# Two post-norm layers on eight cores: another merge order of each engine's chains, another PSUM bank plan, and idle TensorE matmuls in other places

## The chip, the cores and the metric

The kernel runs on all 8 cores of one Trainium2 chip, one program with data of its own on each core. No core waits for another. The metric is the device time of the slowest core in microseconds (us); "before" was run three times.

## What is computed

The reference applies two layers to x of shape (2, 2048, 256), each made of an attention-like part and an FFN-like part, with a layer norm after each residual sum:

```python
x = layernorm(x + L0_attn(x)); x = layernorm(x + L0_ffn(x))
x = layernorm(x + L1_attn(x)); x = layernorm(x + L1_ffn(x))
# L0_attn: q,k,v = rms(x) @ w_qkv.T; q,k = rms(q), rms(k)
#   y = sigmoid(q) * cumsum(exp(k)*v) / cumsum(exp(k));  x + (u * silu(g)) @ w_out.T, [u,g] = y @ w_swiglu.T
# L0_ffn:  x @ W_base + b + shared low-rank + top-2 of 6 low-rank experts (softmax router)
# L1_attn: proj = x @ in_w.T; 4-tap causal conv; silu; dt = softplus(...); s = decay*s + dt*B*X (scan over time)
#   (C*s + D*X) * sigmoid(x @ gate_w.T) @ out_w.T
# L1_ffn:  shared SwiGLU of width 352 + top-2 of 8 experts of width 176 (softmax router, renormalised)
```

The cumulative sums and the scan run along the 2048 tokens, so each core goes over the sequence from its start.

## The kernel before, in words

**Tiles and stages.** A core holds one sequence up to its last tile of 128 tokens and hands in four tiles that it owns. The first attention is done in eight *pieces* of 256 tokens (`PIECES_A`, A0 to A7 here). The first layer's FFN part, the second FFN-like part and the recurrence are done in six *units* (`UNITS`, unit 0 to 5; units 0, 1, 4 and 5 of 256 tokens, units 2 and 3 of 512). What follows for the owned tiles is done in two *groups*, of three tiles and of one. Activations and weights are split in a high and a low fp16 part (`Wh`, `Wl`, `yTh`, `yTl`, `hTh`, `hTl`), and each product is three matmuls (`mm3`, L682 to L685). The weights come in 13 pieces by DMA (`chain_w` on SyncE, L656); ScalarE makes the high part of each in two halves (L965), VectorE the low part (L1315).

**Chains.** Each engine's program is written as up to seven Python generators: `chain_a(0)` and `chain_a(1)` for the even and the odd pieces (letters A and B in the order), `chain_h` for the hidden tiles of both FFNs (H), `chain_b(0)` and `chain_b(1)` for the even and the odd units (L and R), `chain_t` for the groups (T), `chain_w` for the weights (W). A chain yields after each step. The function `merged` takes one step of the chain that the next letter of `ORDER[engine]` names. So an engine's instruction order is a string: 427 steps for TensorE, 445 for ScalarE, 594 for VectorE, 130 for GpSimd, 54 for SyncE. Within a chain the order is fixed; engines run their steps in order, and semaphores join them.

**Banks.** TensorE writes its results to PSUM. Banks 0 and 1 gather the down projections of an FFN. Banks 2 to 7 go to all other results by the string `BANKS`, one digit for each claim. `claim` waits until the reader of the bank's last tile is done (`released`), then takes the next digit.

**Chain A, a piece.** ScalarE squares the tokens (L980), GpSimd forms the root (L1587, L1590), VectorE scales (L1349), TensorE transposes (L706, fp32). ScalarE and VectorE make `aTh` and `aTl` (L985, L1353), then come the qkv projections and the sums of squares (L751), a logarithm and exponentials on ScalarE (L1004 to L1024), VectorE's scans (L1378, L1380), the product on GpSimd (L1595), and `yTh` (ScalarE, L1030) and `yTl` (GpSimd, L1598). The first hidden matmul of unit 0 (`bank<-yTh,Wh`) waits for these two of piece 0, and for weight pieces 2 and 3.

**Hidden tiles.** TensorE forms g and u, ScalarE takes Silu of g (L1049), VectorE multiplies with u (L1400), ScalarE makes `hTh` (L1058), GpSimd `hTl` (L1607), TensorE adds the down projection two tiles later.

**Units.** The tokens are normed, split in halves, and turned by transposing DMAs from SyncE (L646). The low-rank product and the router follow, then a second norm, a second pair of transposing DMAs, the input projections, four convolution taps (L1117, L1447), Silu (L1123), dt (L883, L894), the decays (L1144) and the scans (L1492).

**Function tables.** ScalarE needs one table set for Exp and Ln and another for Silu and Tanh. `table` (L954) loads a set (L957, `ACT_TABLE_LOAD`) where the last one loaded was the other. It stands behind the step's waits.

**Idle matmuls.** `keep_awake(dst, passes)` (L687) multiplies zeros, 512 columns in each pass (L690), into a bank just claimed and not yet written. There are 60 passes: 11 and 6 in piece 0, 20 ahead of the first hidden tile, 8 ahead of unit 2's dt product for the decays, 11 ahead of unit 3's dt and 4 behind it.

## Time and profile before

| what | value |
|---|---|
| median of three runs (lowest, highest) | 381.49 us (379.32, 381.82) |
| span of the profiled execution, slowest core | 378.0 us |
| spans of the other cores | 373.3 to 377.7 us |
| TensorE, VectorE, ScalarE, GpSimd busy in the span | 338.7, 300.3, 277.6, 117.8 us |
| instructions in the profile | 7092 |

The times are device time of a whole execution. The span goes from the first to the last instruction of the profiled one, and no time of a whole execution is given for that one; the median is 3.5 us above its span. TensorE's busy time is modelled, since matmuls overlap: one of 256 columns is shown with 0.27 us, and the next starts 0.11 us later.

### The profile page before, as it was taken

The page shows a single profiled execution, that of the slowest core. Times are in us where ns is not written, and L with a number is a line of the kernel's source. Part 1 is how long each engine was busy: PE and PEld are TensorE (multiplying, and loading weights), DVE is VectorE, ACT ScalarE, POOL GpSimd, SP SyncE. Part 2 cuts the span into 40 slices and gives each one's busy share as a digit, 9 for nine tenths or more (in the row PEclk, how much of TensorE's full clock was granted, in tenths as well). Part 3 has the DMA queues.
Part 4 walks back from the last instruction along what each step waited for, and adds up shares of the span by engine and source line. Part 5 has one row for each costly group of instructions (what it writes and reads, how often), then busy time and mean ns, then how long its engine had stood idle before and what let it go on. Part 6 is the DMA issues. An engine that isn't in the chain of part 4 may idle for free.

```text
span 378.0 us, 7092 instructions; the slowest of 8 cores (373.3 to 378.0 us)
## 1 busy us (share of the span) xinstructions
PE 338.7 (90%) x2508; PEld 234.4 (62%) x2508; DVE 300.3 (79%) x802; ACT 277.6 (73%) x526; POOL 117.8 (31%) x160
## 2 busy tenths in 40 slices
PE   0988979889989999999999898978878999999884
PEld 0575768777576566556785674645646656567772
DVE  2789789896779976867799999987877977887643
ACT  3689889887878889676469759757763989865451
POOL 2003424525212454533412143121352131225233
PEclk9999999999999999999999999989998999999999
DMA  6991096400200033020042003002002010000100
GB/s 146 318 309 40 24 307 234 127 2 2 44 14 2 0 84 112 3 56 2 2 87 53 2 2 56 0 3 56 2 0 56 3 28 2 3 0 2 40 7 14
DMA packets 24427, 21.17 MB, mean 56 GB/s; under 512 B 17816, under 2 KB 22680, under 8 KB 23880
## 3 DMA queue, kind: packets, MB, share of 16 engines
q1 hardware_dynamic: 24392, 20.72, 20.0%
q8 instruction: 20, 0.33, 0.4%
q14 instruction: 15, 0.12, 0.1%
HBM read 15.99 MB, written 0.52 MB: 44 GB/s over the span
## 4 chain that ended last, share of the span: by engine, by line
PE 34%; DVE 22%; ACT 21%; issue 10%; DMA 6%; POOL 4%; SPq 2%; POOLq 0%; ACTq 0%; DVEq 0%
PE bank L683 10%; PE bank L685 8%; PE bank L684 8%; ACT L957 6%; DVE X L1447 6%; DMA xa<-in_x_dram 3%; POOL hTl L1607 3%; ACT hTh L1058 2%; SPq L646 2%; DVE sg L1400 2%; PE bank L751 2%; DVE bn L1219 2%; ACT Wh L965 2%; ACT sg L1049 2%; DMA X<-in_wpack_dram 2%
## 5 line engine op out<-in xcount | busy, mean ns | idle before, releaser
L1607 POOL TENSOR_TENSOR hTl<-sg,hTh 128x256 f16<-128x256 f32 (+5 forms) x76 | 62.3, 822 | 168.0 <-ACT hTh L1058 167.7
L957 ACT ACT_TABLE_LOAD x50 | 64.2, 1283 | 3.0 <-DVE prob L1264 1.5
L683 PE MATMUL bank<-yTh,Wh 128*128 128x256 f16 (+1 forms) x192 | 59.9, 312 | 2.9 <-DVE sg L1400 1.5
L684 PE MATMUL bank<-yTl,Wh 128*128 128x256 f16 (+1 forms) x192 | 59.7, 311 | 0.0
L685 PE MATMUL bank<-yTh,Wl 128*128 128x256 f16 (+1 forms) x192 | 59.7, 311 | 0.0
L683 PE MATMUL bank<-Wh,hTh 128*128 128x256 f16 (+1 forms) x184 | 50.7, 276 | 6.3 <-POOL hTl L1607 5.1
L1049 ACT ACTIVATE sg<-bank 128x256 f32<-128x256 f32 (+5 forms) x76 | 32.1, 425 | 26.2 <-PE bank L685 13.8
L685 PE MATMUL bank<-Wh,hTl 128*128 128x256 f16 (+1 forms) x184 | 50.4, 274 | 0.0
L684 PE MATMUL bank<-Wl,hTh 128*128 128x256 f16 (+1 forms) x184 | 50.3, 273 | 0.0
L1400 DVE SCALAR_TENSOR_TENSOR sg<-bank,sg 128x256 f32<-128x256 f32 (+5 forms) x76 | 35.3, 471 | 14.2 <-ACT sg L1049 6.8
L1447 DVE SCALAR_TENSOR_TENSOR X<-pj,sm,X 128x256 f32<-128x256 f32 (+1 forms) x72 | 43.2, 613 | 2.8 <-ACT X L1117 1.8
L1058 ACT ACTIVATE hTh<-sg 128x256 f16<-128x256 f32 (+5 forms) x76 | 34.3, 454 | 10.4 <-DVE sg L1400 5.0
L683 PE MATMUL bank<-drive,Wh 128*128 128x384 f16 (+4 forms) x128 | 32.3, 273 | 0.3 <-DVE logit L1254 0.2
L685 PE MATMUL bank<-drive,Wl 128*128 128x384 f16 (+4 forms) x128 | 32.2, 272 | 0.0
L684 PE MATMUL bank<-drive,Wh 128*128 128x384 f16 (+4 forms) x128 | 32.2, 272 | 0.0
L683 PEld LDWEIGHTS bank<-Wh,hTh 128*128 128x128 f16 (+1 forms) x184 | 17.9, 97 | 20.5 <-POOL hTl L1607 9.6
L683 PEld LDWEIGHTS bank<-yTh,Wh 128*128 128x128 f16 x192 | 19.0, 99 | 15.8 <-issue 5.8
L683 PE MATMUL bank<-aTh,Wh 128*128 128x256 f16 x96 | 26.2, 273 | 0.4 <-DVE aTl L1353 0.4
L685 PE MATMUL bank<-aTh,Wl 128*128 128x256 f16 x96 | 26.2, 273 | 0.0
L684 PE MATMUL bank<-aTl,Wh 128*128 128x256 f16 x96 | 26.2, 273 | 0.0
L685 PEld LDWEIGHTS bank<-yTh,Wl 128*128 128x128 f16 x192 | 19.0, 99 | 9.2
L1492 DVE TENSOR_TENSOR_SCAN drive<-pj,carry,drive 128x256 f32<-128x256 f32 (+1 forms) x24 | 23.4, 977 | 0.5
(180 smaller groups left out, 829.5 us busy)
## 6 DMA issues: line engine op xcount, KB each, us to landing
xa<-in_x_dram SPq DMA_DIRECT2D x8, 256.0 KB, 6.3
drive<-in_wpack_dram SPq DMA_DIRECT2D x2, 1024.0 KB, 9.1
mine_y<-in_wpack_dram SPq DMA_DIRECT2D x1, 1024.0 KB, 12.7
pj<-in_wpack_dram SPq DMA_DIRECT2D x1, 1024.0 KB, 11.0
tok<-in_x_dram SPq DMA_DIRECT2D x4, 256.0 KB, 6.0
tok<-in_x_dram SPq DMA_DIRECT2D x2, 512.0 KB, 6.1
X<-in_wpack_dram SPq DMA_DIRECT2D x1, 1014.0 KB, 12.1
pj<-in_wpack_dram SPq DMA_DIRECT2D x1, 896.0 KB, 5.6
```

The costliest lines, as they stand in the source:

```text
L646: sp.dma_start_transpose(x_turned(to, u), half_of(s, u, part)).then_inc(xT_in[s].sem, 16)
L683: pe.matmul(dst, lhs[0], rhs[0], start=first, stop=False, skip_group_check=True)
L684: pe.matmul(dst, lhs[0], rhs[1], start=False, stop=False, skip_group_check=True)
L685: return pe.matmul(dst, lhs[1], rhs[0], start=False, stop=last, skip_group_check=True)
L751: mm = pe.matmul(dst[:, q * AN:(q + 1) * AN], ones[:].to_broadcast([P, P]), kqv[:, slots.start + k, cols], start=k == 0, stop=k == KD - 1)
L957: act.preload_act_table_set(functions)
L1049: act.activation(place[0:m], g[0:m, 0:cols], ACT.Silu, scale=IWS).then_inc(silu_ok, 1)
L1058: act.activation(hTh[0:m, n % HR, 0:cols], sg_of(which, u, i)[0][0:m], ACT.Copy).then_inc(h_hi, 1)
L1400: dve.scalar_tensor_tensor(out=h, in0=hidden_bank(which, u, i, "u")[0:m, 0:cols], scalar=IWS, in1=h, op0=ALU.mult, op1=ALU.mult).then_inc( ...
L1447: ins = dve.scalar_tensor_tensor(out=v, in0=pj[s][:, j, k:k + n], scalar=smc("conv_w", j * DCONV + k, 1), in1=v, op0=ALU.mult, op1=ALU.add)
L1492: dve.tensor_tensor_scan(f, pj[s][:, j, HIST:HIST + n], f, carry1[:, j:j + 1], ALU.mult, ALU.add).then_inc(scan_ok[s].sem, 1)
L1607: pool.tensor_tensor(hTl[0:m, n % HR, 0:cols], sg_of(which, u, i)[0][0:m], hTh[0:m, n % HR, 0:cols], ALU.subtract).then_inc(h_lo, 1)
```

## The change

All of `ORDER` and `BANKS` is written anew. The letters of each chain are as many as before, so each chain's steps and their order stay. Steps change places among chains, on average by 1.0 place on TensorE, 2.0 on ScalarE, 2.8 on VectorE, 0.4 on GpSimd and 0.8 on SyncE. `AWAKE` says at which claims idle matmuls run, and `claim` issues them; the calls in the chains go, and 20 passes stand ahead of TensorE's first step, behind the wait for `zero`. That makes 70 passes. On ScalarE `table` stands ahead of the step's waits in all of its places (some are shown, the others are alike). The steps of which the prediction speaks, by their place in the order, before and after:

| engine | step | before | after |
|---|---|---|---|
| TensorE | transposes of piece 0 (of piece 1) | 1 (0) | 0 (3) |
| TensorE | transposes of piece 6 | 154 | 177 |
| TensorE | low-rank product of unit 0 (of unit 1) | 72 (108) | 69 (118) |
| ScalarE | token halves of unit 0 (of unit 1) | 82 (117) | 74 (124) |
| VectorE | router logits of unit 1 | 125 | 138 |
| VectorE | last half of weight piece 12 | 79 | 119 |
| VectorE | third scan of unit 2 | 334 | 348 |
| SyncE | tokens of piece 6 (of piece 7) | 32 (31) | 26 (30) |

```diff
 ORDER = {
-    "PE": ("BAAAAAAAAABBBBBBBBHHAHHHHHHAAAAAAAAHBHHHHHHHHHHHHHBBBHHHHHHBBHHHHBBBHHHHLAHLHHLHHHHHHAAAAHLALHHALAAH"
-           "HHHBHBLLRBBBRLBBBBHLHHHHHRRHLRHHHRHLHLHHHHHRRRRHHHHHHHAHHHHHHRHHHRLHLRHHLLLHLHHHLLHHHAABAAAAAABBBBBB"
...
+    "PE": ("AAABAAAAAABBBBBBBBHHHAHHHAAAAHHAAAAHHHHHHHBHHHHHHBBHBHHBHHHBHHHHHHHBHLBLBHHHHHALHLHHHHAALHAHAHALAAAH"
+           "HHHBHLLLBLBBBBHBBBRHRHHRHHRLHRHHRHLHLHHHHHHRRRHHHHHHHHRHHHHHRHHLHRLHLHRHLHLHLAHHHLLHHBAAAAAAAABBBBBL"
...
-    "ACT": ("BAWWBWWAWWAAWWAAAAWBBWWABABWBAAWBHWAHHHHWHBBAAHBBAAAWHHWBHHWWHHWHHAHBWAAHAHHWWHBAWLHWHHWWHBLBHABLHHH"
...
-    "DVE": ("WBAWWWWAWWBWWAAAAAAAAWWBWBBBABWHBBHBAWWWHWBAHAAWAHAWHAAHBWHWAWLLLHWWHHLWLWHAWHWWLBLLLBLLBLAHBHLLBBBB"
-            "LLHLLLRRRLLLRALBLRBHAAALARRRLRAHARARRRRRLBLLBHLLLLBHLRRRLLBLBBBBRLLLHRRRHLRLRLLLLHHLLRLLRLLARRLLHLRR"
...
-    "SP": ("WBAWWWWWWAWLBWWWRAWWBWLLLLRRRRRBALLLLLRLRRRLLRRRLLRRTT"),
+    "ACT": ("ABWWAWWWABWAWWAABABWWBABAAWBAABWHHAWHWHAHWAHBBHAABBAHHWHBHWHHWHHWHAWAAHBHHLBHHWAHHWAHLHBLBWBHAHWHLHW"
...
+    "DVE": ("WAWWBAWWWBWWWAAAAAAAAWBBWBBBABBHAWHWWHBWWWAAAHBHAABHAHWHAWAWLLLHLHWLHWWHWLLLLLLHLLBALBBLLLLAHBBHWHBB"
+           "BLWRRLRLLWLABLAAHWBWRLLRLALLAHLLLAALABRRRRRHRRLRRLRLRRBRBBLBBLRBHLLHRRRBHRLLLRLLHLHLLLLLRRLLHLLLHRRL"
...
+    "SP": "WBAWWWWWWAWLRBWWWBAWLLWWLLARRLBRRRLLLLRLRRRLLRRRLLRRTT",
...
-BANKS = ("2345672345672345672345675234652374652365235232325357462354623673567573423424565732465732645732645736"
...
+BANKS = ("23456724735632475362475273645273465273527527527572546375263752342673524753245656754632463472563476"
...
+AWAKE = {('A', 0, 'T', 0): 2, ('A', 0, 'qkv', 0): 7, ('H', 0, 0, 0, 'g'): 26, ('B', 2, 'dt', 0, 1): 10,
+         ('B', 3, 'dtp', 0, 0): 2, ('B', 5, 'h112', 0, 0): 2, ('H', 1, 1, 3, 'cw'): 1}
 class Signal:
@@ -699,7 +703,9 @@
                 if old:
                     signal, n = released(old)
                     pe.wait_ge(signal, n)
-                return bank[banks.take(tile)]
+                dst = bank[banks.take(tile)]
+                keep_awake(dst, AWAKE.get(tile, 0))
+                return dst
...
@@ -723,9 +729,6 @@
                 pe.wait_ge(ident_in_ok, 16)
                 for c, h, _, _ in a_pieces(s):
                     dst = claim(("A", h, "T", 0))
-                    if h == 0:
-                        pe.wait_ge(zero_ok, 1)
-                        keep_awake(dst, 11)
                     pe.wait_ge(a_normed[s].sem, a_normed[s].at(c, 1))
                     for k in range(KD):
                         mm = turn(dst[:, k * AN:(k + 1) * AN], lambda t: xa[:, tiles.start + t, :], AT, k)
@@ -734,8 +737,6 @@
                     for g in range(3):
                         dst = claim(("A", h, "qkv", g))
                         if g == 0:
-                            if h == 0:
-                                keep_awake(dst, 6)
                             weights("qkv", c == 0)
                             pe.wait_ge(aT_lo[s].sem, aT_lo[s].at(c, 1))
                         for j in range(2):
@@ -786,8 +787,6 @@
                             dst = claim(("H", which, u, i, kind))
                             m = rows_of(which, i) + (E1 if which and i == 0 and kind == "g" else 0)
                             if i == 0 and kind == "g":
-                                if f == 0:
-                                    keep_awake(dst, 20)
                                 weights("eu" if which else "swi", u == 0)
                                 if which:
                                     pe.wait_ge(t_xT_lo.sem, t_xT_lo.at(u, 4))
@@ -876,8 +875,6 @@
                         yield
 
                     dst = claim(("B", u, "dtp", 0, 0))
-                    if u == 3:
-                        keep_awake(dst, 11)
                     pe.wait_ge(X_ok[s].sem, X_ok[s].at(c, CT))
                     for j in range(CT):
                         mm = pe.matmul(dst[Q * j:Q * (j + 1), 0:n], dt_wide[:, j, :], X[s][:, j, 0:n], start=True, stop=True)
@@ -885,8 +882,6 @@
                     yield
                     for pair in range(0, CT, 2):
                         dsts = [claim(("B", u, "dt", 0, j)) for j in (pair, pair + 1)]
-                        if pair == 0 and u in (2, 3):
-                            keep_awake(dsts[0], 8 if u == 2 else 4)
                         if pair == 0:
                             pe.wait_ge(dt_ok[s].sem, dt_ok[s].at(c, 1))
                         for j, dst in enumerate(dsts, pair):
@@ -944,6 +939,8 @@
                     spread(dst, parts[TS], tiles).then_inc(t_full, 1)
                     yield
 
+            pe.wait_ge(zero_ok, 1)
+            keep_awake(bank[0], 20)
             merged(ORDER["PE"], {"A": chain_a(0), "B": chain_a(1), "H": chain_h(), "L": chain_b(0), "R": chain_b(1), "T": chain_t()})
@@ -965,8 +962,8 @@
                         act.activation(Wh[:, a + at:a + at + m], stage[:, at:at + m], ACT.Copy, scale=WS).then_inc(piece_hi, 1)
                         yield
                     if j == 1:
+                        table(EXP_LN)
                         act.wait_ge(consts_in, 64)
-                        table(EXP_LN)
                         act.activation(negA[:], smc("A_log"), ACT.Exp).then_inc(prep_a, 1)
                         yield
 
@@ -995,32 +992,32 @@
                         act.wait_ge(y_lo[s].sem, y_lo[s].at(c - 1, 1))
                     act.activation(kqv[:, QS, cols], pair(a_bank(h, "qkv", 1)), ACT.Square, scale=IWS).then_inc(sq_in[s].sem, 1)
                     yield
+                    table(EXP_LN)
                     act.wait_ge(a_full[s].sem, a_full[s].at(c, FIRST["sumsq", 0]))
                     act.wait_ge(filled_ok, 1)
-                    table(EXP_LN)
                     if c:
                         act.wait_ge(y_ok[s].sem, y_ok[s].at(c - 1, 1))
                     root = kqv[:, VS, cols]
                     act.activation(root, pair(a_bank(h, "sumsq", 0)), ACT.Ln, bias=eps[:, 0, 0:1],
                                    scale=1.0 / D).then_inc(ms_ok[s].sem, 1)
                     yield
+                    table(EXP_LN)
                     act.wait_ge(ms_ok[s].sem, ms_ok[s].at(c, 1))
-                    table(EXP_LN)
                     act.activation(root, root, ACT.Exp, scale=-0.5).then_inc(rqk_ok[s].sem, 1)
                     yield
...
```

## Rows read from the trace of the kernel before

**Rows 1.** The page: its span and the engines' busy time.

```profile
span 378.0 us, 7092 instructions; the slowest of 8 cores (373.3 to 378.0 us)
...
PE 338.7 (90%) x2508; PEld 234.4 (62%) x2508; DVE 300.3 (79%) x802; ACT 277.6 (73%) x526; POOL 117.8 (31%) x160
```

**Rows 2.** Busy time by stage: from:to, length, each engine, clock, DMA.

```profile
40.00:200.00 160.00, 152.62 (x1113) 109.25 (x1111) 130.05 (x323) 126.75 (x229) 58.91 (x70) 1.00 0.24 67
200.00:300.00 100.00, 87.87 (x614) 58.33 (x612) 87.89 (x248) 71.60 (x131) 28.39 (x37) 0.97 0.09 18
```

**Rows 3.** The page: the chain that ended last, by engine and line.

```profile
PE 34%; DVE 22%; ACT 21%; issue 10%; DMA 6%; POOL 4%; SPq 2%; POOLq 0%; ACTq 0%; DVEq 0%
PE bank L683 10%; PE bank L685 8%; PE bank L684 8%; ACT L957 6%; DVE X L1447 6%; DMA xa<-in_x_dram 3%; POOL hTl L1607 3%; ACT hTh L1058 2%; SPq L646 2%; DVE sg L1400 2%; PE bank L751 2%; DVE bn L1219 2%; ACT Wh L965 2%; ACT sg L1049 2%; DMA X<-in_wpack_dram 2%
```

**Rows 4.** Timeline of TensorE, start: start us, us, what.

```profile
13.22 0.60 PE L706 MATMUL bank<-ident,xa 128*128 128x128 f32 x4
...
15.32 0.27 PE L683 MATMUL bank<-aTh,Wh 128*128 128x256 f16 x1 [0.20 <-DVE aTl L1353]
...
33.83 0.27 PE L683 MATMUL bank<-yTh,Wh 128*128 128x256 f16 x1 [1.41 <-POOL yTl L1598]
```

**Rows 5.** The chain in order of time, start: start us, us, what.

```profile
9.65 3.73 PE bank L690 x11
```

**Rows 6.** Timeline of ScalarE, VectorE, GpSimd and SyncE, start.

```profile
6.00 0.71 SPq L666 DMA_DIRECT2D mine_y<-in_wpack_dram  x1
...
7.17 0.42 ACT L980 ACTIVATE aTh<-xa 128x256 f16<-128x256 f32 x1 [0.54 <-DMA xa<-in_x_dram]
...
9.28 0.61 DVE L1349 TENSOR_SCALAR xa<-xa,a_stat 128x256 f32<-128x256 f32 x2 [0.87 <-POOL a_stat L1590]
...
12.01 1.02 DVE L1315 SCALAR_TENSOR_TENSOR Wl<-X,Wh 128x384 f16<-128x384 f32 x2 [1.18 <-ACT Wh L965]
...
21.18 0.69 ACT L1004 ACTIVATE kqv<-bank,eps 128x512 f32<-128x512 f32 x1 [0.55 <-PE bank L751]
...
28.76 0.67 ACT L1004 ACTIVATE kqv<-bank,eps 128x512 f32<-128x512 f32 x1
...
30.03 1.57 POOL L1595 TENSOR_TENSOR kqv<-kqv 128x512 f32<-128x512 f32 x1 [20.78 <-ACT kqv L1024]
```

**Rows 7.** DMA issues of weight piece 3: KB, us to landing.

```profile
mine_y<-in_wpack_dram SPq DMA_DIRECT2D x1, 1024.0 KB, 12.7
```

**Rows 8.** The chain in order of time, 244 to 300 us.

```profile
256.73 0.87 PE bank L690 x4
```

**Rows 9.** Busy time of the two stretches with half the clock.

```profile
251.20:254.60 3.40, 3.40 (x19) 2.42 (x17) 2.32 (x10) 1.61 (x4) 1.56 (x3) 0.50 0.00 0
285.30:288.70 3.40, 3.40 (x18) 2.65 (x17) 1.62 (x3) 0.56 (x1) 0.00 (x0) 0.50 0.47 95
```

**Rows 10.** Groups by line, ScalarE: count, busy us, mean ns, idle before.

```profile
L957 ACT ACT_TABLE_LOAD x50 | 64.2, 1283 | 3.0 <-DVE prob L1264 1.5 <-POOL hTl L1607 0.2 <-PE bank L685 0.2
```

**Rows 11.** Timeline of ScalarE, 142 to 146 us.

```profile
142.51 1.28 ACT L957 ACT_TABLE_LOAD   x1
143.80 0.47 ACT L1144 ACTIVATE pj<-bank,negA 128x256 f32<-128x256 f32 x1
...
145.22 0.42 ACT L980 ACTIVATE aTh<-xa 128x256 f16<-128x256 f32 x1 [0.67 <-DMA xa<-in_x_dram]
```

**Rows 12.** Timeline of TensorE and SyncE, 104 to 187 us.

```profile
105.51 0.29 PE L683 MATMUL bank<-xTh,Wh 128*118 128x256 f16 x1 [1.08 <-DMA xTl<-X]
...
136.26 1.26 SPq L646 DMA_TRANSPOSE xTl<-X  x1
...
140.04 0.27 PE L683 MATMUL bank<-xTh,Wh 128*128 128x256 f16 x1
...
186.73 0.27 PE L683 MATMUL bank<-aTh,Wh 128*128 128x256 f16 x1
```

**Rows 13.** DMA issues around 136.3 us: us to landing.

```profile
xTl<-X SPq DMA_TRANSPOSE x1, 2.5
```

50 lines of the change are left out of this document (25 added, 25 removed).

## The prediction, made before the change was timed

> **What bounds the kernel now.** I read the page's span and busy lines first, then busy time by stage, then the chain that ended last, and then the timelines at the places where the change moves something. The profiled execution spans 378.0 us on the slowest core, and the fastest has 373.3 [rows 1], so one core speaks for all. The three times have their median at 381.49 us, 3.5 us above that span. I carry these 3.5 us as what lies around the span, and make the sum on the span. What a measurement of this kernel can tell from no change is about 1%, 3.8 us.
>
> TensorE is busy for 338.7 us of 378.0, VectorE for 300.3, ScalarE for 277.6 [rows 1]. The stages say where that matters. From 40 to 200 us TensorE is busy for 152.6 of 160 us: all its matmuls have to pass, and any microsecond by which this stretch begins earlier is a microsecond at its end. From 200 to 300 us it is busy for 87.9 of 100 with a clock of 0.97, and VectorE has the same 87.9: there the two wait for each other in turn [rows 2]. The chain that ended last agrees: 34% TensorE, 22% VectorE, 21% ScalarE, no line over 10% [rows 3]. No single wait can bring much; the useful questions are how early the full stretch begins, and what is on the chain only because of the order.
>
> **The first 34 us, the largest term.** Before, chain B goes first on TensorE: piece 1 is transposed at 8.56 us, then 11 idle matmuls run, and only at 13.22 us come the transposes of piece 0, which all later work needs. The chain shows these 11 as 3.73 us on it [rows 4, 5]. The first of them start 0.43 us apart (512 columns at the lower level), the last 0.22, so they pay for waking the clock. Now 20 idle matmuls start as soon as zero is set, at about 1 us; at eight of 0.43 us and twelve of 0.22 that is 6.1 us, over by 7.2 us, before any data is there. And piece 0 goes first. Its squares can't start earlier than before: ScalarE took them at 7.17 us, having waited for their transfer, and VectorE scaled the piece, as soon as GpSimd had its root, from 9.28 to 9.89 [rows 6]. The transposes then run at 10.0 to 10.6 us, the ScalarE copy (0.60) to 11.2, the VectorE remainder (0.69) to 11.9. The last half of the qkv weights then is what comes last: VectorE made it from 12.01 to 13.03, behind a wait for ScalarE's half of it [rows 6]. Projections start at 13.2 us where they started at 15.32: 2.1 us earlier.
>
> Not all of that survives the next stage. ScalarE has the conversion of weight piece 3 ahead of piece 0's logarithm, and that piece lands at 6.00 + 12.7 = 18.7 us; with about 1.05 us for the conversion the logarithm starts at 19.8 where it started at 21.18, a gain of 1.4 [rows 6, 7]. From there to the denominator of piece 0 the steps are the old ones. Between its logarithm and its exponential ScalarE then took piece 1's logarithm (28.76, with 0.52 us to the next start); now that stands ahead of both, where ScalarE had time. So GpSimd's product, which began at 30.03, begins 1.4 + 0.5 = 1.9 us earlier, and with it the yTh copy, the remainder and the first hidden matmul: 31.9 instead of 33.83 us [rows 4, 6]. The 26 idle matmuls claimed ahead of it, instead of 20, are 5.6 us at 0.217; they begin when the sums of piece 1 end, near 27.9 before and near 26.1 now, so they are over at 31.7 and just fit. **Term: -2.0 us.** Its bounds: 0, if the 26 or a weight piece hold the first hidden matmul; -3.7, the idle matmuls on the chain. I take 2.0, since that is where the conversions nearest by let it come.
>
> **Idle matmuls elsewhere.** In all there are 70 for 60. Behind the first hidden tile stood 23: 8 ahead of unit 2's decays, 11 and 4 in unit 3. Now 15 stand there: 10, 2, 2 and 1. The four of unit 3 are on the chain for 0.87 us, because the wait for dt had already ended [rows 8]; they go. The ten filled time in which TensorE waited and I cost them at nothing; if that cover is gone they cost 10 x 0.22 = 2.2 us. **Term: -0.9 us**, bounds -0.9 and +2.2. What the fillers are for shows too: TensorE ran at 0.50, its 1.2 GHz level, from 251.2 to 254.6 and from 285.3 to 288.7 us, 3.4 us each, so each costs 1.7 us at most [rows 9]. The second lies behind the output projection's wait for GpSimd, and the new order leaves that wait bare as well: unchanged. The first lies behind a wait of 2.11 us of unit 3's dt product; now that has 2 idle matmuls instead of 11, but three of unit 2's scan steps, 2.8 us by their durations, now stand behind unit 3's taps on VectorE instead of ahead. I take zero, bounds -1.7 and +1.7. The Trainium skill says in "TensorE: Matmul & The Clock Gate" (What's actually happening) that the throttled state is the default and activity releases it. By that rule fewer idle matmuls in front of unit 3 speak against this change; by the rows it is the length of the wait that decides, and that shrinks.
>
> **Table loads.** Counting the switches between the two function sets along ScalarE's order gives 50 before (the trace has 50) and 48 after: three pairs go (unit 1's router exponential among the hidden Silus, unit 2's last decays, unit 4's router joined to unit 3's last decay), two loads come when unit 3's decays are split otherwise and two when unit 5's are. Two at 1.283 us are 2.6 us. Moving the load ahead of its wait can give at most the idle time ahead of the loads, and that is 3.0 us in all 50: the waits were nearly always over when the load began [rows 10]. So ScalarE can get back 5.6 us. The chain has L957 for 5.7% of 378.0, 21.5 us of the 64.2 [rows 3, 10], one third, so a third of it counts. **Term: -1.9 us**, bounds 0 and -5.6. Under "What ACT_TABLE_LOAD costs" the Trainium skill's page "ScalarE: Activation LUTs" adds a drain of about 1380 ns to each load; by that the two loads would be worth 5.3 us and, by the same third, the term would be 2.8 us. The trace doesn't agree: behind the load at 142.51 the next instruction starts at 143.80 [rows 11].
>
> **The transfers of pieces 6 and 7.** They stood on SyncE behind unit 1's second pair of transposing DMAs, so they were issued only at 138.2 us. ScalarE waited 0.67 us for them, and took up its other work [rows 11]. Now piece 6 is asked for ahead of unit 1's first pair, piece 7 ahead of its second. What is late next is ScalarE itself. **Term: -0.7 us**, bounds 0 and -0.7.
>
> **The rest of the re-merge** moves steps by few places: mean 1.0 place on TensorE, 2.0 on ScalarE, 2.8 on VectorE. All matmuls, activations and VectorE operations stay, with their shapes. Weight pieces 10 to 12, which only the last FFN needs, go back by up to 40 places on VectorE; unit 0 comes forward by 3 to 16 places, and unit 1 goes back. Piece 6's transposes go back by 23 places, to about 177 us; their remainder then ends near 182.6, and TensorE wanted it at 186.73 [rows 12], so that has 4 us of cover. The bank plan costs nothing by itself: a claim waits only where the reader of that bank is late, and those readers move with the order. **Term: 0**, with +5.2 us (below) on one side and on the other a third of the 12.1 us for which TensorE is idle from 200 to 300 us, -4.0 [rows 2].
>
> Sum: 2.0 + 0.9 + 1.9 + 0.7 = 5.5 us. 378.0 - 5.5 = 372.5 us of span, and with the 3.5 us around it **376.0 us**.
>
> **Rivals.** (a) Only the start counts: loads and transfers were hidden by VectorE, and the chain's shares are only one of several chains of nearly equal length. Then 381.49 - 2.0 = 379.5 us. For it speaks that no line has over 10% of the chain; against it that ScalarE's loads stand on the chain in every stage. (b) The order also closes a third of TensorE's idle time from 200 to 300 us: 376.0 - 4.0 = 372.0 us. For it speaks that ScalarE is idle there for 28.4 of 100 us [rows 2] while the others wait in turn, which is order and not work; against it that unit 3 and the tail of unit 4 keep nearly their old order. (c) **Slower: unit 1 comes too late.** Its first product on TensorE goes from step 108 to 118, behind all of piece 5's projections and its sums, from 105.51 to about 112.0 us in old times, 6.5 us later, and its router on VectorE goes back by 13 steps. Its input projections began at 140.04 on data that landed at 136.26 + 2.5 = 138.8 us [rows 12, 13]: a cover of 1.3 us. If VectorE doesn't make up for the delay, TensorE stands still in its fullest stretch for 6.5 - 1.3 = 5.2 us. The gains in the middle then vanish under it and only the start is kept: 381.49 + 5.2 - 2.0 = 384.7 us, and with a clock fall in that hole (1.7) 386.4. It decides from a delay of 1.3 us on. Against it: at the start of unit 1's second norm VectorE's old and new order have the same steps behind them.
>
> **How the numbers follow.** Forecast 376.0: 0.44. (a): 0.25. (b): 0.16. (c): 0.15. 1% faster is below 377.7 us, 1% slower above 385.3. The forecast's case is below 377.7 in three of four, (b) wholly, (a) in one of eight: 0.33 + 0.16 + 0.03 = 0.52, and I say 0.54. (c) is above 385.3 in two of three, and what I haven't thought of is added: 0.11. The rest, 0.35, is within 1%. The range takes in (b) with 1 us more and (c) as priced without the clock: 371 to 385 us. The forecast's own is 373 to 379.
>
> **What would show it.** The first hidden matmul (yTh, Wh) at 31.8 us and the first projection at 13.2; 48 loads on L957's successor with more idle time behind them than ahead; no line of idle matmuls on the chain after 35 us; piece 6's squares without a wait for DMA; TensorE's busy share of 40 to 200 us unchanged and that of 200 to 300 us above 88%. The forecast is wrong if the first hidden matmul isn't earlier by 1 us, if TensorE waits for unit 1's transposed tokens near 140 us, or if there are more than two falls of the clock.

## The result, and the profile after

| | before | after |
|---|---|---|
| median of four runs each, us | 380.59 | 370.22 |
| lowest and highest, us | 379.32, 381.82 | 369.37, 370.80 |
| after / before, 95% interval | | 0.9739 (0.9715 to 0.9764) |
| span of the profiled execution, slowest core (the others), us | 378.0 (373.3 to 377.7) | 368.8 (364.3 to 367.1) |

The change takes 2.6% off, about 10 us. The forecast was 376.0, with a range from 371: the sign was right, the gain forecast was half of what came, and the time lies 0.8 us below the range. In some executions the cores of a die show a lower clock and take some per cent longer; ratios and intervals leave these out, some medians below take them in, and e1 has only two executions without them.

One thing has to be set right first. `table` is not ahead of all of its step's waits: in the hidden tiles' Silu (L1043) it stands ahead of the wait for room (`h_lo`), and still behind the wait for TensorE's g tile:

```python
act.wait_ge(hidden_in, hidden_full[which, u, i, "g"])
...
table(SILU_TANH)
if free > 0:
    act.wait_ge(h_lo, free)
```

The page of the kernel after, with its span, its busy time and its chain (answering to [rows 1, 3]):

```profile
span 368.8 us, 7087 instructions; the slowest of 8 cores (364.3 to 368.8 us)
PE 338.9 (92%) x2518; PEld 235.5 (64%) x2518; DVE 299.6 (81%) x802; ACT 274.9 (75%) x524; POOL 122.7 (33%) x160
...
PE 48%; DVE 21%; DMA 10%; ACT 8%; issue 7%; POOL 5%; SPq 0%; POOLq 0%; DVEq 0%; ACTq 0%
PE bank L687 15%; PE bank L689 13%; PE bank L688 13%; DMA pj<-in_wpack_dram 6%; DVE bn L1216 3%; DMA xTl<-X 3%; DVE X L1444 2%; DVE tok L1210 2%; POOL stat L1572 2%; DVE drive L1489 2%; DVE sg L1397 2%; DVE Wl L1312 2%; DVE tok L1229 2%; PE
```

TensorE is busy for as long as before (338.9 against 338.7 us), idle matmuls included. So the 9.2 us of span are idle time of TensorE: 378.0 - 338.7 = 39.3 us before, 368.8 - 338.9 = 29.9 after. ScalarE's share of the chain fell from 21% to 8%. By stretches of time, first after, then the two stretches of before that [rows 2] don't have (columns as there):

```profile
0.00:40.00 40.00, 34.32 (x205) 22.70 (x206) 27.55 (x62) 28.35 (x51) 7.27 (x13) 0.96 0.65 199
40.00:200.00 160.00, 157.60 (x1142) 112.37 (x1140) 137.08 (x348) 129.92 (x238) 63.38 (x72) 1.00 0.23 67
200.00:300.00 100.00, 85.22 (x633) 58.21 (x631) 88.24 (x257) 72.03 (x137) 31.47 (x41) 0.97 0.09 19
300.00:368.80 68.80, 61.77 (x545) 42.22 (x543) 46.75 (x138) 44.59 (x101) 20.59 (x35) 0.99 0.04 10
```

```profile
0.00:40.00 40.00, 27.97 (x179) 19.50 (x180) 28.21 (x64) 28.53 (x53) 6.42 (x13) 1.00 0.66 192
...
300.00:378.00 78.00, 70.20 (x609) 47.28 (x607) 54.18 (x170) 50.71 (x116) 24.05 (x40) 1.00 0.04 12
```

TensorE's idle time goes from 12.0 to 5.7 us up to 40 us (the idle matmuls of the start are part of that), from 7.4 to 2.4 between 40 and 200, from 12.1 to 14.8 between 200 and 300, and from 7.8 to 7.0 behind. The stretch that the prediction took for full gave 5 us. From 200 to 300 us this count shows no gain, but its two windows don't hold the same steps: unit 4 starts at 206.0 us before and at 199.2 after. Counted by steps (table below), TensorE goes from unit 4 to the eighth tile of unit 5 in 59.0 us instead of 61.9. The start, on TensorE (start us, us, what; core 1):

```profile
0.93 7.01 PE L694 MATMUL bank<-zero 128*128 128x512 f16 x22 [0.93 <-DVE zero L1544]
9.69 0.65 PE L712 MATMUL bank<-ident,xa 128*128 128x128 f32 x4 [1.75 <-DVE xa L1346]
10.18 1.69 PE L694 MATMUL bank<-zero 128*128 128x512 f16 x7
12.69 0.28 PE L687 MATMUL bank<-aTh,Wh 128*128 128x256 f16 x1 [0.82 <-DVE Wl L1312]
...
32.49 0.37 PE L687 MATMUL bank<-yTh,Wh 128*128 128x256 f16 x1 [2.18 <-POOL yTl L1595]
```

and the same first hidden matmul on core 0:

```profile
31.93 0.27 PE L687 MATMUL bank<-yTh,Wh 128*128 128x256 f16 x1 [1.20 <-POOL yTl L1595]
```

The 20 idle matmuls and the two of the next claim are over at 7.94 us, ahead of all data. Projections start at 12.69 us where they started at 15.32 [rows 4], the first hidden matmul at 31.93 where it started at 33.83. On core 1 the clock fell just there; that is one of its three stretches at the lower level (0.50, 1.2 GHz), the last two as on four of the other cores, up to 3 us earlier there (from:to, length, engines, clock):

```profile
32.40:35.80 3.40, 3.31 (x16) 2.40 (x17) 2.88 (x6) 2.43 (x3) 1.55 (x2) 0.50 0.00 0
```

```profile
223.60:227.00 3.40, 3.06 (x9) 1.31 (x10) 2.91 (x5) 2.04 (x4) 1.46 (x2) 0.50 0.00 0
244.10:247.50 3.40, 3.09 (x15) 2.22 (x16) 3.20 (x11) 1.03 (x3) 1.56 (x3) 0.51 0.00 0
```

Core 1 is the slowest by 1.7 us, and 3.4 us at half the clock cost it up to 1.7. The group of table loads (count, busy us, mean ns, idle before):

```profile
L954 ACT ACT_TABLE_LOAD x48 | 61.6, 1283 | 6.9 <-PE bank L689 6.1
```

Two loads fewer, as counted. But 6.9 us of idle time stand ahead of them even now, where [rows 10] had 3.0 for loads *behind* their waits. 6.1 of the 6.9 end at TensorE: they are the waits for g tiles, which stand ahead of the load in every version of the kernel. Even so they were the first sign that the new order's switches stand in other places than the old one's.

**Where the lead is made.** One step's first matmul can be found in every trace, since each chain keeps its order. The table gives its start in us, median of the eight cores. "Unit 1" is the first hidden tile of unit 1 in the first FFN (each unit likewise), "tile 8" the second product (u) of the eighth, "last" the last down projection of the second FFN. It holds most of the experiments too. Each row is one execution: e9, e10, e11, e18 and the kernel after are the same program up to 57 us, and at unit 0's tile 8 they lie 0.7 us apart (53.1 to 53.8), so a single difference below 1 us tells little.

| kernel | first projection | unit 0 | unit 0, tile 8 | unit 1 | unit 2 | unit 3 | unit 4 | unit 5, tile 8 | last |
|---|---|---|---|---|---|---|---|---|---|
| before | 14.8 | 33.3 | 56.6 | 62.0 | 94.3 | 144.4 | 206.0 | 267.9 | 369.9 |
| e1 loads ahead | 15.3 | 33.8 | 56.9 | 63.0 | 95.2 | 145.5 | 207.1 | 268.3 | 369.7 |
| e3 order alone | 13.3 | 32.9 | 55.0 | 60.4 | 90.6 | 138.7 | 203.3 | 263.1 | 369.5 |
| e5 order, idle plan | 13.3 | 32.6 | 54.3 | 59.6 | 89.7 | 137.8 | 202.8 | 263.7 | 369.5 |
| e13 ahead to 198 | 13.3 | 32.2 | 53.7 | 59.2 | 88.3 | 136.2 | 199.8 | 260.6 | 365.6 |
| e14 ahead from 198 | 13.3 | 32.1 | 53.7 | 59.0 | 89.1 | 137.2 | 202.3 | 261.8 | 364.0 |
| e9 new to 57 | 13.2 | 32.3 | 53.8 | 62.0 | 94.8 | 145.0 | 207.2 | 269.5 | 370.7 |
| e17 e9, one step moved | 12.9 | 31.7 | 53.3 | 57.9 | 92.4 | 142.6 | 204.6 | 267.1 | 370.4 |
| e18 new to 95 | 12.7 | 31.6 | 53.1 | 58.4 | 87.6 | 141.1 | 203.2 | 265.5 | 367.9 |
| e10 new to 134 | 12.9 | 31.7 | 53.2 | 58.6 | 87.9 | 138.1 | 199.8 | 262.1 | 364.0 |
| e11 new to 198 | 13.0 | 31.8 | 53.5 | 59.0 | 88.1 | 136.0 | 199.0 | 261.2 | 364.2 |
| e15 old to 57 | 13.3 | 32.2 | 55.5 | 61.0 | 89.5 | 137.4 | 201.2 | 259.9 | 362.5 |
| after | 12.9 | 31.9 | 53.4 | 58.8 | 87.9 | 135.8 | 199.2 | 258.2 | 360.4 |

The kernel after leads before by 3.2 us at unit 1, by 8.6 at unit 3, by 6.8 at unit 4, by 9.7 at unit 5's eighth tile, and by 9.5 at the end.

### The profile page after: what moved, and what is told of

The parts are those of the page before. It is cut to its first block, busy times and chain, and to the rows that moved or that the text cites. A ratio compares the mean times of both kernels' runs of the same rounds, so it can differ in the third digit from the quotient of the medians.

```text
span 368.8 us, 7087 instructions; the slowest of 8 cores (364.3 to 368.8 us)
## 1 busy us (share of the span) xinstructions
PE 338.9 (92%) x2518; PEld 235.5 (64%) x2518; DVE 299.6 (81%) x802; ACT 274.9 (75%) x524; POOL 122.7 (33%) x160
## 4 chain that ended last, share of the span: by engine, by line
PE 48%; DVE 21%; DMA 10%; ACT 8%; issue 7%; POOL 5%; SPq 0%; POOLq 0%; DVEq 0%; ACTq 0%
PE bank L687 15%; PE bank L689 13%; PE bank L688 13%; DMA pj<-in_wpack_dram 6%; DVE bn L1216 3%; DMA xTl<-X 3%; DVE X L1444 2%; DVE tok L1210 2%; POOL stat L1572 2%; DVE drive L1489 2%; DVE sg L1397 2%; DVE Wl L1312 2%; DVE tok L1229 2%; PE bank L752 1%; DMA xa<-in_x_dram 1%
## 5 line engine op out<-in xcount | busy, mean ns | idle before, releaser
L1604 POOL TENSOR_TENSOR hTl<-sg,hTh 128x256 f16<-128x256 f32 (+5 forms) x76 | 63.9, 842 | 147.8 <-ACT hTh L1055 147.5
L954 ACT ACT_TABLE_LOAD x48 | 61.6, 1283 | 6.9 <-PE bank L689 6.1
L687 PE MATMUL bank<-yTh,Wh 128*128 128x256 f16 (+1 forms) x192 | 60.7, 316 | 3.8 <-POOL yTl L1595 2.2
L688 PE MATMUL bank<-yTl,Wh 128*128 128x256 f16 (+1 forms) x192 | 60.5, 315 | 0.0
L1046 ACT ACTIVATE sg<-bank 128x256 f32<-128x256 f32 (+5 forms) x76 | 32.2, 426 | 20.5 <-PE bank L689 11.8
L1397 DVE SCALAR_TENSOR_TENSOR sg<-bank,sg 128x256 f32<-128x256 f32 (+5 forms) x76 | 35.3, 470 | 14.8 <-PE bank L689 6.8
L1444 DVE SCALAR_TENSOR_TENSOR X<-pj,sm,X 128x256 f32<-128x256 f32 (+1 forms) x72 | 42.2, 598 | 2.7 <-ACT X L1114 1.9
L687 PE MATMUL bank<-drive,Wh 128*128 128x384 f16 (+4 forms) x128 | 32.2, 273 | 0.5 <-DVE drive L1521 0.5
L688 PE MATMUL bank<-drive,Wh 128*128 128x384 f16 (+4 forms) x128 | 32.1, 272 | 0.0
L689 PE MATMUL bank<-drive,Wl 128*128 128x384 f16 (+4 forms) x128 | 32.1, 272 | 0.0
L1489 DVE TENSOR_TENSOR_SCAN drive<-pj,carry,drive 128x256 f32<-128x256 f32 (+1 forms) x24 | 24.5, 1020 | 0.4
```

Of the source, the lines that this page charges most:

```text
L687: pe.matmul(dst, lhs[0], rhs[0], start=first, stop=False, skip_group_check=True)
L688: pe.matmul(dst, lhs[0], rhs[1], start=False, stop=False, skip_group_check=True)
L689: return pe.matmul(dst, lhs[1], rhs[0], start=False, stop=last, skip_group_check=True)
L954: act.preload_act_table_set(functions)
L1046: act.activation(place[0:m], g[0:m, 0:cols], ACT.Silu, scale=IWS).then_inc(silu_ok, 1)
L1397: dve.scalar_tensor_tensor(out=h, in0=hidden_bank(which, u, i, "u")[0:m, 0:cols], scalar=IWS, in1=h, op0=ALU.mult, op1=ALU.mult).then_inc( ...
```

## The experiments

### One part of the change at a time

e1 is the kernel before with `table` ahead of the waits, e2 the kernel before with the new idle matmuls, e3 the kernel before with the new `ORDER` and `BANKS`. e5 is the kernel after with `table` behind the waits again, e6 the kernel after with the old idle matmuls.

```diff
 e1                                            e5
-  act.wait_ge(dt_log[s].sem, ...)             -  table(EXP_LN)
   table(EXP_LN)                                  act.wait_ge(dt_log[s].sem, ...)
+  act.wait_ge(dt_log[s].sem, ...)             +  table(EXP_LN)
```

> The kernel before with one edit: each table load stands ahead of its step's waits. Order theory (the gain of 10.4 us comes from the order of the steps): within 1 us of before, since only 3.0 us of idle time stood ahead of all 50 loads, 380 us. Loads theory (ScalarE's loads held the chains, and most of the gain comes from taking them in idle time): 377 us or less.

> The kernel before with one edit: the new plan of idle matmuls (20 ahead of all, then 2, 7, 26, 10, 2, 2, 1), order and banks as before. Piece 0 then no longer waits for 11 idle matmuls. Idle-matmul theory: the first projection comes about 2 us earlier and the whole follows, 378.5 us. Order theory: piece 0 still stands second, the first hidden matmul gains at most 1 us, and behind that the old order holds it: 380 us, within 1 us of before.

> The kernel before with the new order and the new bank plan alone; idle matmuls and table loads as before (11 idle matmuls then stand behind the claim for piece 0's transposes, which comes first). Order theory: 7 to 9 us faster than before, 372 to 373 us, the rest of the 10.4 being the start. Loads theory: at most 5 us faster, since the order was made for loads ahead of waits. If parts add up, this one's gain and those of e1_hoist and e2_idle sum to 10.4 us.

> The changed kernel with each table load put back behind its step's waits; order, banks and idle matmuls are the new ones. In e3_order (new order, loads behind the waits) ScalarE was idle for 16.0 us ahead of its loads, in the changed kernel for 7.0. Pairing theory (the new order sets switches where ScalarE has to wait, and only the load ahead of the wait makes use of it): 4 to 6 us slower than the changed kernel, 375 us. Rival (order and idle matmuls make the gain, loads are hidden): within 1.5 us of it, 371 us.

> The changed kernel with the idle matmuls where they were before: 11 behind the claim for piece 0's transposes, 6, 20, then 8, 11 and 4. Pairing theory: the start loses 0.5 to 1 us, and TensorE's clock falls at the start and once more near the end, 1.5 to 2.5 us, so 373 us. Rival (idle matmuls are what the order needed most, as e3_order's clock of 0.98 and its slow last FFN suggest): 376 us or more.

Measured, as ratio to before:

| | loads behind their waits | loads ahead |
|---|---|---|
| old order, old idle matmuls | 1 | e1: 380.2 and 381.0 us beside 381.1 |
| old order, new idle matmuls | e2: 0.9984 (0.9971 to 0.9998) | |
| new order, old idle matmuls | e3: 0.9950 (0.9922 to 0.9977) | e6: 0.9759 (0.9721 to 0.9797) |
| new order, new idle matmuls | e5: 0.9930 (0.9907 to 0.9952) | after: 0.9739 (0.9715 to 0.9764) |

The order alone brings 0.5%, the loads alone nothing that shows, the two together 2.4%. This was not expected: the order alone was to give 7 to 9 us and gives 2, and the parts do not add up to the whole. In both rows of the new order the loads ahead of their waits are worth 1.9%, 7 us (by the medians 8.0). The group of loads in e1, e3 and e5 shows where this comes from, with the idle time that stands ahead of them:

```profile
L957 ACT ACT_TABLE_LOAD x50 | 64.2, 1283 | 0.9
```

```profile
L957 ACT ACT_TABLE_LOAD x48 | 61.6, 1283 | 16.1 <-PE bank L685 3.7
```

```profile
L954 ACT ACT_TABLE_LOAD x48 | 61.6, 1283 | 17.4 <-PE bank L689 5.6
```

In the old order 3.0 us of waiting end at a load [rows 10], and e1 leaves 0.9. In the new order it is 16.1 us: its switches stand where ScalarE waits anyway. Then a load behind the wait comes on top of it, and a load ahead of the wait is hidden in it. Not all of that time is within reach. What ends the idle time ahead of the loads (us, times), TensorE's g tiles in e5 and in the kernel after:

```profile
  PE bank L689: 5.6, 5
```

```profile
  PE bank L689: 6.1, 6
```

These stay. All other waits ahead of loads, 11.8 us in e5, are 0.8 in the kernel after. One such place on ScalarE, near 71 us, in e5 and in the kernel after:

```profile
71.05 0.41 ACT L1055 ACTIVATE hTh<-sg 128x256 f16<-128x256 f32 x1
72.71 1.28 ACT L954 ACT_TABLE_LOAD   x1 [1.24 <-PE bank L752]
74.00 0.69 ACT L1001 ACTIVATE kqv<-bank,eps 128x512 f32<-128x512 f32 x1
```

```profile
71.52 0.41 ACT L1055 ACTIVATE hTh<-sg 128x256 f16<-128x256 f32 x1
71.95 1.28 ACT L954 ACT_TABLE_LOAD   x1
73.24 0.69 ACT L1001 ACTIVATE kqv<-bank,eps 128x512 f32<-128x512 f32 x1
```

From the `hTh` copy to the logarithm it is 2.95 us in e5 and 1.72 in the kernel after: 1.23 us, nearly the whole load, in one of 48 places. The logarithm starts 0.01 us behind the end of its load. The Trainium skill puts, in "ScalarE: Activation LUTs" (What ACT_TABLE_LOAD costs), a drain of about 1380 ns on top of the load's 1283 ns. This trace shows the 1283 and no drain.

Part of what the loads bring comes by way of TensorE's clock. The mean granted clock of a core, as median over the executions that the ratios take, is 0.993 for the kernel before, 0.981 for e3, 0.984 for e5, 0.985 for e6 and 0.989 for the kernel after. As a stretch is either at 1.2 or at 2.4 GHz, this makes 5 us of the span at 1.2 GHz before, 14 in e3, 12 in e5 and 8 after. 4 us more at half the clock, in e5 against the kernel after, cost up to 2 us, so up to 2 of the 7 us can be falls of the clock that TensorE no longer has. Against the kernel before, the 9 us more of e3 cost up to 4.5 us; that the order alone brings so little can in part be this. How much of either reached the end was not measured.

The table of starts tells where the order alone is lost. e5 leads before by 6.6 us at unit 3, by 3.2 at unit 4 and by 0.4 at the last step; the kernel after, the same but for the loads, keeps 8.6, 6.8 and 9.5.

### Where the loads count

e13 puts only the 23 loads up to 198 us ahead of their waits, e14 only the 25 behind it.

```diff
-            def table(functions):
+            def table(functions, early=False):
-                if loaded[-1:] != [functions]:
+                if loaded[-1:] != [functions] and not (early and len(loaded) >= 23):
...
+                    table(EXP_LN, True)
                     act.wait_ge(dt_log[s].sem, dt_log[s].at(c, 1))
                     table(EXP_LN)
```

> The changed kernel, in which only the first 23 of the 48 table loads stand ahead of their waits (those up to 198 us); the other 25 stand behind them. Theory A (a load that runs inside a wait shortens the chain where it stands, and such gains add up): at 199 us the kernel with all loads behind waits is 3.6 us later than the changed kernel, and 9.1 us later at the last hidden tiles. So this kernel is at 199 us as early as the changed kernel (fourth unit's first hidden tile near 199) and then loses 4.5: about 374.5 us. Rival B (the lead won ahead of 198 us is given back, as e9's was): 378 us. Rival C (only the loads up to 198 matter): 370.5 us.

> The changed kernel, in which only the last 25 of the 48 table loads (from 198 us on) stand ahead of their waits. Theory A (gains add up): unit 4's first hidden tile at 203 us as with no load ahead, and from there on no further loss: about 373.8 us. Rival B (only the last stage's loads count, the earlier lead is given back anyway): 370.3 us. Rival C (only the loads up to 198 matter): 378 us.

Measured: e13 0.9837 (0.9786 to 0.9887), its lowest time 374.20 us; e14 373.31 us, 0.9808 (0.9762 to 0.9854). Both lie between e5 (0.9930) and the kernel after (0.9739), as theory A has it. At the last step e13 is 3.9 us earlier than e5 and e14 5.5 us (table); together 9.4, and all loads give 9.1. So the hidden loads of either part shorten the chain, and what is won ahead of 198 us is not given back under this order.

### Which stretch of the order counts

Each of these kernels has the loads ahead of their waits and the new idle matmuls. Its steps come from the new order up to a time T of the kernel after and from the old order behind it, or the other way round. The bank plan is the one of the step's own order, with other digits at the few claims where that bank would not be free.

```diff
-ORDER[engine] = all steps in the new order
+ORDER[engine] = steps that start ahead of T in the new order, then all others in the old order
     T = 57 (e9), 95 (e18), 134 (e10), 198 (e11)
     old ahead of 57, then new (e15); new from 57 to 134 alone (e16); old from 134 to 198 alone (e12)
```

> The changed kernel, with the new order for all steps that start ahead of 57 us in its trace (the first unit's hidden tiles) and the old order for the rest; loads ahead of waits and the new idle matmuls stay. Early theory (the gain is made in the first 134 us): about 377.5 us, since the first hidden matmul of unit 1 comes 3.2 us earlier in the changed kernel (median of the cores), and the old order passes that on. Spread theory (every stretch gives its share): the same here; the two part in the next run.

> New order up to 134 us (the first hidden matmul of unit 3), old order behind it. Early theory: 372 us, as at that point the changed kernel leads by 8.6 us. Spread theory: 374 us or more.

> New order up to 198 us (the first hidden matmul of unit 4), old order behind it. The lead there is 6.8 us in the changed kernel, 1.8 less than at 134 us. If the stretch from 134 to 198 loses time by its order, this one is 1 to 2 us slower than e10_new_to_134, 374 us. If that loss is only TensorE being full (the lead can't be used), it is as fast or faster.

> New order, but old order for the steps that start from 134 to 198 us. If the new order itself loses the 2.4 us there (55.5 us from the first hidden matmul of unit 3 to the last sums of piece 7, where the old one took 53.1), this one is 2 us faster than the changed kernel, 368 us, and beats both. If TensorE is full there, no faster than it, 370 us.

> The order of before for all that starts ahead of 57 us (in the changed kernel's time), the changed order behind it; loads ahead of their waits and the new idle matmuls throughout. Against the changed kernel only the first 57 us differ. Theory A (what the first 57 us of the new order win is kept when the new order follows, since unit 0 and the tokens of pieces are then ready where it needs them): slower than the changed kernel by the 2.8 us by which before is late at the eighth hidden tile: about 373 us. Rival B (the early part is worth nothing, as e9 with the old order behind it): within 0.7 us of the changed kernel, 370.2 us. Rival C (the two parts need each other, weights and pieces converted early feed what the new order takes up next): 375 us or more.

> The changed order only for what starts between 57 and 134 us, the order of before ahead of it and behind it; loads ahead of their waits and the new idle matmuls throughout. Theory A (the 7 us between e9 and e10 belong to the stretch from 57 to 134 us by itself): 380.8 - 7.0 = about 374 us. Rival B (they need the new order ahead of it too, since the early lead is first used there): 377 us, that is the 2.8 us of the early part are missing and little else. Rival C (the pair only works with what follows it): 380 us.

> As e9 and e10, with the changed order up to 95 us and the order of before behind it. Theory A (the gain of the stretch from 57 to 134 us is made where the order spreads the last eight weight halves over ScalarE and VectorE, from 57 to 95 us; what follows only keeps it): as e10, 373.7 us, with TensorE's waits in the stretch from 57 to 100 us below 1 us. Rival B (half of it comes behind 95 us, from unit 0's input projections and unit 1's later place): 376.5 to 377.5 us. Rival C (the order behind 95 us must be the new one, else all is given back): 380 us.

| kernel | median us | ratio to before, 95% |
|---|---|---|
| e9 new to 57 | 380.79 | 0.9995 (0.9969 to 1.0021) |
| e18 new to 95 | 377.48 | 0.9927 (0.9895 to 0.9959) |
| e10 new to 134 | 373.74 | 0.9813 (0.9779 to 0.9847) |
| e11 new to 198 | 373.37 | 0.9805 (0.9766 to 0.9843) |
| e12 old from 134 to 198 | 371.88 | 0.9777 (0.9744 to 0.9811) |
| e15 old to 57 | 371.69 | 0.9742 (0.9701 to 0.9784) |
| e16 new from 57 to 134 | 375.19 | 0.9846 (0.9808 to 0.9885) |
| after, all new | 370.22 | 0.9739 (0.9715 to 0.9764) |

Of 2.6%, 1.8% comes with the stretch from 57 to 134 us (e9 to e10), 0.7% of it up to 95 us and 1.1% behind (e18); 1.5% is there with that stretch alone (e16). All of these have the loads ahead, so this is another division of the same 2.6%: the 1.8% for a stretch and the 1.9% for the loads overlap and must not be added. From 134 to 198 us nothing comes with the old order behind it (e10 to e11); with the new order on both sides, the old one in that stretch costs 0.4% (e12), inside the intervals. The last 0.7% come behind 198 us, and there most of it early: from unit 4 to the eighth tile of unit 5 it is 62.2 us in e11 and 59.0 in the kernel after. The start is worth nothing with the old order behind it (e9). With the new one behind it, e15 against the kernel after, it is 0.0% by the ratios, 1.5 us by the medians, 2.1 us by the last step in the table: small, its size not settled. Of the expectations, e9's 377.5 us missed, e12 came out slower than the kernel after where 370 or less was expected, and e15's theory A asked for more than came.

The waits of TensorE (waited for: us in total, times, longest) from 57 to 134 us, before and after:

```profile
PE bank L683 <- DMA xTl<-X: 1.1, 1, 1.1
PE bank L683 <- DVE sg L1400: 0.9, 1, 0.9
PE bank L683 <- POOL hTl L1607: 0.7, 2, 0.5
PE bank L683 <- issue: 0.6, 1, 0.6
...
```

```profile
PE bank L687 <- POOL hTl L1604: 0.2, 1, 0.2
```

Before it waits nine times, 4.5 us in all (four smaller groups of one wait each are left out); after it, once, 0.2 us. One thing that the new order moves there are the halves of weight pieces 9 to 12: ScalarE made the eight between 56.4 and 74.5 us before, and makes them between 57.5 and 95.5 now (starts, medians of the cores), so that fewer copies of hidden tiles are queued behind them. That this closes the waits is a reading of the two orders. No run shows it by itself, and e18, which has all of the new order up to 95 us, gets 0.7 of the 1.8%.

### Why the early lead was lost

e17 is e9 with two ScalarE steps exchanged: the first half of weight piece 9 and the eighth `hTh` of unit 0. So the half stands behind the `hTh` copy, and the exponential of piece 2 between them, with its table load, stands behind it too.

```diff
-    "ACT": ("ABWWAWWWABWAWWAABABWWBABAAWBAABWHHAWHWHAHWAHBHHAABBAHHWHBHWHHWHHWWAHBWAAHAHHWW...
+    "ACT": ("ABWWAWWWABWAWWAABABWWBABAAWBAABWHHAWHWHAHWAHBHHAABBAHHWHBHWHHWHHWHAWBWAAHAHHWW...
```

> Kernel e9 with one ScalarE step moved: the first half of weight piece 9, which waits 1.33 us for its transfer at 57.1 us and puts a table load and an exponential behind it, now stands behind the eighth hidden tile of unit 0 instead of ahead of it. In e9 the down projection of that tile waits 3.22 us for it and the matmuls after it run at half spacing. Theory A (this one wait eats the lead): unit 1's first hidden tile in hand, H of unit 1, starts at 59.5 us instead of 62.0, and the lead is kept from there: 380.8 - 2.5 = 378.3 us. Rival B (the wait goes, but the old order behind it gives the lead back at the next steps, since other inputs come at their own times): first hidden tile of unit 1 near 60, 380.5 us at the end. Rival C (the wait only moves to the next consumer of ScalarE): 62.0 at that tile and 380.8 us.

ScalarE in e9, then what TensorE waited for there:

```profile
57.09 0.94 ACT L962 ACTIVATE Wh<-mine_y 128x880 f16<-128x880 f32 x1 [1.33 <-DMA mine_y<-in_wpack_dram]
58.05 1.28 ACT L954 ACT_TABLE_LOAD   x1
59.34 0.63 ACT L1011 ACTIVATE kqv<-kqv 128x512 f32<-128x512 f32 x1
59.88 0.40 ACT L1055 ACTIVATE hTh<-sg 128x256 f16<-128x256 f32 x1
```

```profile
61.28 0.39 PE L687 MATMUL bank<-Wh,hTh 128*128 128x256 f16 x1 [3.22 <-POOL hTl L1604]
```

and both in e17:

```profile
56.43 0.40 ACT L1055 ACTIVATE hTh<-sg 128x256 f16<-128x256 f32 x1
...
58.69 0.92 ACT L962 ACTIVATE Wh<-mine_y 128x880 f16<-128x880 f32 x1
```

```profile
58.44 0.28 PE L687 MATMUL bank<-Wh,hTh 128*128 128x256 f16 x1 [0.18 <-POOL hTl L1604]
```

The transfer of weight piece 9 lands at 57 us, whatever TensorE has won till then. In the old order ScalarE waits for it with a load, an exponential and the `hTh` copy queued behind, so who comes earlier only waits longer. With the two exchanged the wait of 3.22 us is gone, and unit 1 starts at 57.9 instead of 62.0 us (table), earlier than the 59.5 of theory A. The wait had a second price: on four of the eight cores of e9 the clock falls to 1.2 GHz near 61 us, for 3.4 us, and in e17 on none. Of the gain of 4.1 us at unit 1, 1.7 are gone again at unit 2; on core 0 TensorE of e17 waits there 1.4 us for ScalarE's and 1.5 us for VectorE's `sg`, where e9 has 0.5 for the two.

The lead is 2.6 us at unit 4 and 2.4 at unit 5's eighth tile; only 0.9 are left at the first hidden tile of the second FFN (292.4 against 293.3, medians of the cores). No wait takes it: from 268 to 288 us TensorE waits for the same results in both and as long (one core of e17 has 0.7 us more). It is the clock. It falls to 1.2 GHz between 280 and 286 us on six cores of e17 and on four of e9, and the cores on which it falls lose 1.3 to 1.7 us there. On core 0, e9 and then e17:

```profile
284.00:288.00 4.00, 3.24 (x26) 2.55 (x26) 3.52 (x8) 0.87 (x2) 0.43 (x1) 1.00 0.50 100
```

```profile
282.80:286.20 3.40, 3.27 (x16) 2.28 (x17) 1.84 (x4) 0.63 (x1) 0.08 (x1) 0.50 0.52 105
```

This may be chance of the two executions traced: over all that were timed, e17 has the higher granted clock (median 0.9885 against 0.985). The time is 379.0 us, 0.9966 (0.9951 to 0.9981), against 0.9995 for e9: by the ratios 1.1 us reach the end. Theory A is right in the place; the price lies between its 2.5 us and the 0.3 of rival B.

### Weights late, in the old order

e4 is the kernel before with the last five halves of the weights (pieces 10 to 12) made later on ScalarE and VectorE, and nothing else.

```diff
 (steps of ScalarE in the old order; VectorE's five likewise, 18 to 33 places later)
-... W10.0 W10.1 W11.0 W11.1 W12.0 W12.1 ...
+... W10.0 ... W10.1 ... W11.0 ... W11.1 ... W12.0 ... W12.1
```

> The kernel before with only weight pieces 10 (second half), 11 and 12 converted later, from 67 to 78 us back to some 80 to 97 us. Weights theory (five conversions of 0.95 us on ScalarE and 1.1 us on VectorE stood ahead of unit 0 and pieces 3 and 4, where TensorE waits for both engines): 2 to 3 us faster, 378 us, most of what the new order gains between 60 and 100 us. Rival (unit 0's place in the order does it, the conversions fill time that is idle anyway): within 1 us of before.

It came out slower: 385.74 us, 1.0116 (1.0093 to 1.0139). From 57 to 134 us TensorE waits for 8.1 us in all, where it was 4.5. The longest wait is the one near 99 us for the bank that VectorE's `tok` step reads. That step stands behind a half of weight piece 10 to 12 (`Wl`), first VectorE, then TensorE:

```profile
97.76 1.06 DVE L1315 SCALAR_TENSOR_TENSOR Wl<-mine_y,Wh 128x896 f16<-128x896 f32 x1
98.73 0.68 DVE L1213 SCALAR_TENSOR_TENSOR tok<-bank,tok 128x512 f32<-128x512 f32 x1
```

```profile
99.47 0.39 PE L683 MATMUL bank<-yTh,Wh 128*128 128x512 f16 x1 [1.95 <-DVE tok L1213]
```

The halves now sit where the old order has unit 0's and unit 1's norms on VectorE. The new order takes them late as well, but moves those steps too. So this part of it, in these places, can't be had alone; that unit 1's later place is what makes room for it is argued, not shown.

### The idle matmuls

e7 is the kernel after without the 15 late ones, e8 without the 20 first ones. Neither leaves out any computation.

```diff
 e7
-AWAKE = {..., ('H', 0, 0, 0, 'g'): 26, ('B', 2, 'dt', 0, 1): 10, ('B', 3, 'dtp', 0, 0): 2, ...}
+AWAKE = {..., ('H', 0, 0, 0, 'g'): 26}
 e8
-            keep_awake(bank[0], 20)
```

> The changed kernel without the idle matmuls of units 2, 3 and 5 and of the last FFN (10, 2, 2, 1); those of the first 32 us stay. If they keep the clock up: one or two more falls of 3.4 us on each core, up to 1.7 us each, 372 us. If they only fill time: within 0.5 us of the changed kernel, whose clock falls near 221 and 242 us with them.

> The changed kernel without the 20 idle matmuls ahead of everything. The transposes of piece 0 and the first projections then run at the lower clock: 36 + 8 matmuls at about twice their time cost up to 3 us for as long as they come last, but weight piece 1 lands only then, so I expect 1 to 2 us slower than the changed kernel, 371.5 us; no difference if the 2 and 7 that are left wake the clock in time.

e7: 372.01 us, 0.9763 (0.9727 to 0.9800). e8: 372.74 us, 0.9789 (0.9752 to 0.9826). So the 15 are worth 0.2%, which is within the intervals, and the 20 are worth 0.5%. In e7 the clock stays low for longer; core 1 has this stretch, three times as long as the one at 223.60 in the kernel after:

```profile
215.90:226.10 10.20, 8.74 (x33) 4.17 (x34) 8.38 (x15) 7.86 (x14) 3.10 (x3) 0.50 0.27 51
```

In e8 the seven idle matmuls behind the first transposes run 0.43 us apart, which is 512 columns at 1.2 GHz, and hold up the projections:

```profile
10.69 3.04 PE L694 MATMUL bank<-zero 128*128 128x512 f16 x7
13.57 0.27 PE L687 MATMUL bank<-aTh,Wh 128*128 128x256 f16 x1
```

In the kernel after the same seven take 1.69 us on all cores, and the first projection starts at 12.9 us in the median, where e8 has 13.8. But the 20 don't ensure it. e7 is the same program up to 200 us, and in its trace six cores run the seven slower, core 4 for one:

```profile
10.88 3.19 PE L693 MATMUL bank<-zero 128*128 128x512 f16 x7
```

By the Trainium skill, "TensorE: Matmul & The Clock Gate" (What's actually happening), the throttled state is the default and activity releases it; e8 agrees, with 3.04 to 3.19 us for the seven on all eight cores against 1.69 in the kernel after.

## Why the prediction had the sign right and the size wrong

**The start, -2.0: the step happened.** First projection forecast for 13.2 us, 12.9 on the median core; first hidden matmul forecast for 31.8, 31.9 on the median core. The forecast counted from core 0 of before (33.83); the median core of before has 33.3, so the gain there is 1.4 us. What failed is the silent step behind it, that an earlier begin of the full stretch is an earlier end. With the old order behind it e9 keeps nothing.

**Idle matmuls, -0.9: small, as forecast, and not for the reason given.** Under the old order the whole plan gives 0.16% (e2), under the new one 0.2% (e6 to after). No idle matmul is on the chain behind 35 us. The ten ahead of the decays were costed at nothing and with a loss if their cover went; without them and the other five e7 is 0.2% slower by the ratios, 1.8 us by the medians, so they cost nothing and bring little. The falls of the clock moved, to 223.6 and 244.1 us on core 1, and with the one at 32.4 it has three, where at most two were forecast. That "it is the length of the wait that decides" is true in part: the falls stand behind long waits, but in e9 near 61 us core 2 falls behind 2.96 us and core 1, behind 3.43 us, does not.

**Table loads, -1.9: the step that failed most.** "Moving the load ahead of its wait can give at most the idle time ahead of the loads, and that is 3.0 us" is true of the old order, and e1 confirms it with nothing gained. But the same change writes the order anew. Under it 16.1 us stand ahead of the loads (e3), and moving them is worth 7 to 8 us of time. The bound of 5.6 was no bound. The third of the chain was too small a share as well: of the 11.8 us ahead of e5's loads that a load ahead of its wait can reach, about two thirds came back as time, up to 2 us of it perhaps through the clock.

**Transfers of pieces 6 and 7, -0.7: the step happened.** The squares of piece 6 start without a wait for their transfer, where [rows 11] had 0.67 us:

```profile
143.44 0.42 ACT L977 ACTIVATE aTh<-xa 128x256 f16<-128x256 f32 x1
```

Its worth wasn't measured by itself. It belongs to the stretch from 95 to 134 us: e10 already asks for piece 6 at 95 us and has no such wait, where e18 asks for it behind 134 us and waits 0.42 us. So it is in the 1.1% between the two, together with all else that moves there.

**The rest of the re-merge, 0: failed.** "Weight pieces 10 to 12 go back, unit 0 comes forward, unit 1 goes back" stood there with no price. That is where 1.8% come from (e9 to e10), all of the new order from 57 to 134 us, with the loads ahead; without that e5 still wins 4.2 us between unit 1 and unit 3, and loses them later. The error was made at the first stage: 152.6 of 160 us read as full, though the missing 7.4 us are waits, and the order can close them. It closed 5.0. The upper bound of the gain was put on the stretch from 200 to 300 us alone.

**What lies around the span, 3.5: too much.** It was read from the median of three executions and the span of another. In every execution in which both are known it is 2.0 to 2.1 us (370.77 against 368.8 after). The sum with 2.0 is 374.5; 1.5 of the 5.8 us by which the forecast missed are this, and no mechanism.

**Rivals.** (a), only the start counts, falls: the start counts least. (b), 372.0 us, came nearest. Its step happened in part: behind 198 us the order brings 0.7%, 2.5 us, of the 4.0 (e11 to after). But its other terms are the forecast's, with too little for the loads and nothing for 57 to 134 us, so its nearness is in part luck. What it would have been read by, TensorE's idle time from 200 to 300 us, rose from 12.1 to 14.8 us. Its largest waits there, after (waited for: us, times, longest):

```profile
PE bank L687 <- DMA xTl<-X: 4.4, 4, 2.1
PE bank L687 <- DVE tok L1210: 2.9, 1, 2.9
PE bank L687 <- POOL hwl L1615: 1.8, 1, 1.8
```

(c), unit 1 too late, falls. TensorE's only wait between 138 and 160 us is this one:

```profile
156.67 0.40 PE L687 MATMUL bank<-xTh,Wh 128*118 128x512 f16 x1 [0.22 <-DMA xTl<-X]
```

Its busy share from 40 to 200 us was to stay as it was and went from 95.4% to 98.5%; that from 200 to 300 was to pass 88% and fell to 85.2%, over a window that holds later steps than before.

**What stays open:** which moved steps close the waits between 57 and 134 us, how much of the loads' worth is TensorE's clock, how much the first 57 us are worth under the new order, and which steps make the 0.7% behind 198 us.

## What to carry to other kernels

A bound read from the trace of before holds only for the order of before: where a change moves steps *and* moves something relative to their waits, count what stands ahead of the moved thing in the new order, or price the two as a pair. A lead is lost where a step waits for something that comes at its own time; at each transfer that lands at its own time, look what is queued behind the engine that waits for it. And an engine that is busy for 95% of a long stretch still has idle time of its own, so list its waits there before taking the stretch as full. To compare two orders, compare the start of the same step and not a window of time, and look at the granted clock before a wait is blamed.

## What the runs showed of the hardware

A load of ScalarE's table takes its 1283 ns and no more: the next instruction starts 0.01 us behind it, and as it needs no data it can run inside a wait for another engine (2.95 against 1.72 us at one place). TensorE's clock is 0.50 for 3.4 us behind a wait of 2.18 us on core 1, where core 0, with a wait of 1.20 us for the same product, runs the next matmuls 0.11 us apart. The same program so gets another clock on another core, and in another execution: the seven idle matmuls near 11 us take 1.69 us on all cores of the kernel after, and 2.4 to 3.2 us on six cores of e7, which is the same up to there. The clock falls behind long waits of TensorE, but not behind each: near 61 us of e9 it falls on core 2 behind a wait of 2.96 us and stays on core 1 behind 3.43 us.
